# The second round's first chunk and its logits ahead of the border's third score unit on TensorE

### What is the reference?

```python
# attention of layer 0: 16 heads of width 8
scores = norm * einsum('hbqk,hbnk->hbqn', Q, K)
attn = softmax(scores, axis=-1)
...
# expert network of layer 0
for _ in range(LOOPS):                      # LOOPS = 2
    zn = _rmsnorm(z, norm_w)
    x = zn.reshape(T, D)
    combine = _combine_weights(x, w_macro, w_micro)   # logits, softmax, top k
    h = silu(einsum('td,efd->tef', x, w1))            # 8 experts of 256
    y = einsum('tef,edf->ted', h, w2)
    mixed = einsum('ted,te->td', y, combine)
    z = z + mixed.reshape(B, S, D)
```

### Which lines change?

On TensorE, the last of the units of point C0 + 2 (`behind`) is issued at point C0 + 3, and the logits move from point C0 + 2 to behind the first chunk of the second round. The order in a batch's border goes from transposes, logits, units one, two and three, chunk 0, unit four to transposes, units one and two, chunk 0, logits, unit three, unit four. `x_order` follows: chunk 0 now takes the bank that the logits had, chunk 1 waits until ScalarE has read chunk 0, and chunk 2 until VectorE has read the logits. The two calls of `late` with 18.5 and 18.75 issue nothing, as no place in the tables has such a value. The programs of the other engines keep their order.

```diff
+BORDER_UNITS = 1
...
         for loop in range(LOOPS):
-            x_order += [("zT", loop, 0), ("lg", loop, 0)] if loop else []
+            x_order += [("zT", loop, 0)] if loop else []
             for c in range(C0):
                 x_order.append(("u", loop, c))
+                if loop and c == 0:
+                    x_order.append(("lg", loop, 0))
...
                     if c is not None:
                         chunk(loop, c)
+                        if loop and c == 0:
+                            bank_free("lg", 1, 0)
+                            e.wait_ge(w.xT_ok, of.xT_ok + 2)
+                            logits(x_of("lg", 1, 0), w.lg_ps)
...
-                    elif q == C0 + 2:
-                        bank_free("lg", 1, 0)
-                        e.wait_ge(w.xT_ok, of.xT_ok + 2)
-                        logits(x_of("lg", 1, 0), w.lg_ps)
-                    for n in range(UNITS):
-                        if (UNIT_AT if b else UNIT_FIRST)[n] == q:
+                    if q == C0 + 3:
+                        if b:
+                            late(b - 1, C0 + 2.5, PE_AT)
+                        for n in behind:
+                            unit(n)
+                        if b:
+                            late(b - 1, C0 + 2.75, PE_AT)
+                    places = [n for n in range(UNITS) if (UNIT_AT if b else UNIT_FIRST)[n] == q]
+                    behind = places[len(places) - BORDER_UNITS:] if q == C0 + 2 else []
+                    for n in places:
+                        if n not in behind:
                             unit(n)
                     if b:
                         late(b - 1, q, PE_AT)
```

### What does the profiler show before the change?

One profiled execution on the slowest core, in us unless ns is written; L12 is line 12 of the kernel. 1 busy time (PEld: TensorE's weight loads), 2 busy tenths in 40 slices (PEclk: granted clock), 3 DMA queues, 4 the chain that ended last, 5 costly groups with the idle time before them and its releaser, 6 DMA issues.

```text
span 1214.3 us, 19100 instructions
## 1 busy us (share of the span) xinstructions
PE 1116.9 (92%) x7002; PEld 727.8 (60%) x7002; DVE 859.2 (71%) x1903; ACT 772.6 (64%) x1450; POOL 411.5 (34%) x347
## 2 busy tenths in 40 slices
PE   6989999999999999999999999999999999999867
PEld 4654466745767267763768446674576826776256
DVE  8776589566995579864895658956699557975174
ACT  3447775576745866477654777557674586646854
POOL 4212052521553143621535205252155314351043
PEclk9989998999999999999989999899999999989978
DMA  5100200011000110002000020001100011000000
GB/s 212 38 2 2 81 10 2 1 38 54 10 2 10 51 41 1 3 11 72 18 1 3 11 80 10 3 1 37 55 10 2 10 49 35 1 2 12 1 1 9
DMA packets 21572, 30.10 MB, mean 25 GB/s; under 512 B 2628, under 2 KB 17349, under 8 KB 21221
## 3 DMA queue, kind: packets, MB, share of 16 engines
q1 hardware_dynamic: 21480, 28.89, 7.4%
HBM read 20.07 MB, written 8.81 MB: 24 GB/s over the span
## 4 chain that ended last, share of the span: by engine, by line
PE 65%; ACT 19%; DVE 12%; issue 3%; POOL 2%; ACTq 0%; POOLq 0%; DVEq 0%
PE ps_u L621 16%; ACT probs L913 8%; PE ps_u L721 6%; PE ps_u L416 5%; PE ps_s L637 4%; PE ps_s L653 4%; PE ps_u L417 4%; PE ps_u L420 4%; DVE smax L1391 3%; PE ps_m L381 3%; ACT part_y L881 2%; PE ps_m L557 2%; PE ps_y L557 2%; DVE z L1416 2%; DVE inv L1334 2%
## 5 line engine op out<-in xcount | busy, mean ns | idle before, releaser
L1391 DVE TENSOR_REDUCE smax<-ps_s 128x2 f32<-128x1024 f32 x256 | 305.3, 1218 | 63.9 <-PE ps_s L637 61.6
L913 ACT ACTIVATE probs<-ps_s 128x1024 f32<-128x1024 f32 x256 | 245.3, 1024 | 42.7 <-PE ps_s L653 42.1
L621 PEld LDWEIGHTS ps_u<-w_sb,hid 128*128 128x128 f32 x2048 | 243.6, 192 | 32.8 <-ACT hid L897 20.0
L621 PE MATMUL ps_u<-w_sb,hid 128*128 128x128 f32 x2048 | 252.5, 277 | 7.2 <-ACT hid L897 6.5
L897 ACT ACTIVATE hid<-ps_u 128x512 f32<-128x512 f32 x256 | 151.3, 598 | 137.2 <-PE ps_u L420 134.6
L976 POOL TENSOR_TENSOR z<-z,part_y 128x512 f32<-128x512 f32 x96 | 128.7, 1340 | 207.4 <-ACT part_y L881 206.4
L881 ACT ACTIVATE part_y<-ps_u,cw 128x128 f32<-128x128 f32 x384 | 109.4, 370 | 89.1 <-PE ps_u L621 83.7
L721 PE MATMUL ps_u<-probs,v_aug 128*32 128x512 f32 x1024 | 136.4, 604 | 13.2 <-ACT probs L913 7.1
L416 PE MATMUL ps_u<-x_hi,w_hi 128*128 128x512 f32 x256 | 131.7, 514 | 6.6 <-ACT hid L897 3.2
L637 PE MATMUL ps_s<-k_st,q_st 64*128 64x512 bf16 x512 | 94.3, 404 | 11.0 <-DVE smax L1391 10.6
L417 PE MATMUL ps_u<-x_hi,w_lo 128*128 128x512 f32 x256 | 104.2, 407 | 0.0
(11 more groups left out here) (292 smaller groups left out, 1876.8 us busy)
## 6 DMA issues: line engine op xcount, KB each, us to landing
scr_q<-work SPq DMA_DIRECT2D x8, 384.0 KB, 2.8
scr_k<-work SPq DMA_DIRECT2D x8, 384.0 KB, 2.5
q_st<-scr_q SPq DMA_DIRECT2D x32, 96.0 KB
k_st<-scr_k SPq DMA_DIRECT2D x32, 96.0 KB
x_next<-in_x SPq DMA_DIRECT2D x8, 256.0 KB, 2.9
q_st<-scr_q SPq DMA_DIRECT2D x32, 64.0 KB
k_st<-scr_k SPq DMA_DIRECT2D x32, 64.0 KB
out<-outb SPq DMA_DIRECT2D x8, 256.0 KB, 2.9
```

Source lines behind the costliest of these rows:

```text
L621: i = e.matmul(bank[:, t * P:(t + 1) * P], hid[:, m % RING, t * P:(t + 1) * P], w2_sb[:, m, :], start=c == 0, stop=c == 1)
L913: a(probs[:, v % 2, 2 * pair:2 * pair + 2, :], ps_s[:, 2 * pair:2 * pair + 2, :], ACT.Exp, scale=float(HD) ** -0.5).then_inc(w.p_ok, 1)
L1391: e.tensor_reduce(smax[:, t, first:first + 3:2], ps_s[:, bank:bank + 2, :], AX.X, ALU.max).then_inc(w.max_ok, 1)
```

### What were the times without the change?

| | before |
|---|---|
| median of 3 runs, us | 1216.68 (1216.55 to 1219.03) |
| profiled execution, us | 1216.38 |
| its span in the profile, us | 1214.3 |
| mean granted TensorE clock | 0.969 |
| PE busy, share of the span | 92% |
| PEld (weight loads) | 60% |
| DVE | 71% |
| ACT | 64% |
| POOL | 34% |
| chain that ended last | PE 65%, ACT 19%, DVE 12%, issue 3%, POOL 2% |

### What did the forecast say?

VectorE's maxima, for which TensorE waits, were taken to bound the border. Six borders at 1.4 us, one at 0.35 and the first batch at about 0.8 make 9.5; a tenth absorbed leaves 8.5: 1208.2 us, range 1202.5 to 1214.5.

### Did it help?

Run time went down by 0.6%.

The change made the kernel faster: 1210.46 us (1208.67 to 1211.74, 5 runs) against 1216.68 us (1216.24 to 1219.03, 5 runs); the ratio is 0.994, with a 95% interval of 0.9927 to 0.9954.

The account below looks back on a forecast made before the run.

Parts of the forecast that it names:

- That the chunk and the logits fill the wait, and that the maxima start as soon as x is split: Last batch's border: chunk and logits fill TensorE's 1.11 us wait; VectorE's maxima start at 1061.9 instead of 1062.23.
- That the expert product starts 1.4 us earlier in a border with a low clock, and 0.35 us earlier at full clock: Behind unit four: expert product at 1064.8 instead of 1066.17 at clock 0.50; only 0.35 us gained at clock 1.00.
- That 1.4 us reach the end in six borders: Six borders with the lower clock each shorten the whole time by 1.4 us, before about a tenth is absorbed.
- a tenth off for VectorE's later results: About a tenth of the summed 9.5 us gain is absorbed by VectorE's later results, leaving 8.5 us.
- That the clock might stay full in some borders and bring more: The filled wait may keep TensorE's clock from falling in some borders; six like the fourth batch's end near 1204 us.
- The rival: Wait only moves behind unit three, clock low in every border; about 1 us more in seven, 1221 us; slower 0.08.
- The forecast of 1204 us: End time if six borders ran like the fourth batch's, which had a granted clock of 1.00.
- The first batch: forecast to gain 0.8 us: The first batch's share of the summed gain, taken as about 0.8 us.
- The forecast of 8.5 us: Whole kernel: total gain left of 9.5 us after about a tenth is absorbed, giving 1208.2 us.

Follow-up runs that it names:

- the changed kernel without the ten products: The changed kernel minus the ten products that nothing reads ahead of the transposes (WARM 10 to 0); 1217.46 us, ratio 0.9992 to the kernel before.

### Why the time fell as forecast, and where the reasons were off

**The main cause.** TensorE stands still less while it waits for VectorE's maxima, and its granted clock then falls less often and for a shorter time. In the borders of batches 2 to 8 the time at 1.2 GHz fell from 33.6 us to 10.1 us, and this is worth 5 to 6 of the 8.5 us that the change saves between the second border and the eighth. The number that shows it: four products that nothing reads, put into the wait of the unchanged kernel, kept the clock full in five of seven borders and took 5.3 us off the same piece, without any work being done earlier. These pieces are from one profiled execution of each kernel; the medians agree, as the filler alone gave a ratio of 0.9959 and the whole change 0.994. The remaining 3 us are the order's own gain, about 0.5 us in each of six intervals.

**The interval against the clock.** With the old order a batch took 142.9 us from border to border where the clock stayed at 1.00, 143.8 and 144.1 us with 3.4 us at the low clock, and 144.6 to 145.3 us with 6.7 us. With the new order it took 142.5 us at the full clock, and 143.4 and 143.6 us with 3.4 us at the low one. So 3.4 us at half the clock cost about 1 us, and what the order adds at an equal clock is 0.4 to 0.5 us (at the full clock 142.9 against 142.5 us; with 3.4 us low the means are 143.9 and 143.5 us, of two intervals each).

**That the chunk and the logits fill the wait, and that the maxima start as soon as x is split: right.** The 1.11 us ahead of unit three and VectorE's 0.35 us are gone, and 0.65 us stand ahead of unit four.

**That the expert product starts 1.4 us earlier in a border with a low clock, and 0.35 us earlier at full clock: right in place, near in size.** In the last batch it starts 4.73 us after the copy to xT instead of 6.16 us, 1.4 us earlier. At full clock, in the fourth batch, it was 4.52 us (488.91 - 484.39) instead of 5.04 us (488.38 - 483.34), 0.52 us earlier.

**That 1.4 us reach the end in six borders: wrong. This is the step that failed.** The sum took the low clock as a given in six borders, multiplied a local gain by six and took a tenth off for VectorE's later results. But most of the local gain is given back: with 3.4 us at the low clock in both kernels the interval was 0.4 us shorter. Where the gain goes is seen at full clock, within a few microseconds. The transposes of the maxima, some 5 us further on in TensorE's timeline, wait for VectorE in both kernels. The kernel before, then the changed one, in the fourth batch:

```profile
492.44 0.38 PE L381 MATMUL ps_u<-ident_b,mp 128*24 128x128 bf16 x4 [0.29 <-DVE mp L1403]
```

```profile
493.51 0.38 PE L384 MATMUL ps_u<-ident_b,mp 128*24 128x128 bf16 x4 [0.82 <-DVE mp L1415]
```

With the copies to xT at 483.3 and 484.4 us both stand 9.1 us behind it: the wait has grown by what TensorE had won. VectorE, which had started its maxima 0.4 us sooner, lost that to GpSimd. Its small subtraction for the second round's router (128 x 16 elements) took 1.13 us instead of 0.67 us, and ended as GpSimd's product ended, at 489.93 + 1.28 = 491.21 us. The changed kernel:

```profile
490.11 1.13 DVE L1182 TENSOR_TENSOR ld<-lg,lm 128x16 f32<-128x16 f32 x1
491.17 0.18 DVE L1183 TENSOR_TENSOR ld<-lg,lm 128x32 f32<-128x32 f32 x1
```

```profile
489.93 1.28 POOL L1015 TENSOR_TENSOR ws<-mem,probs 128x512 f32<-128x512 f32 x1
```

In the kernel before it was the same pair with another overlap, 489.50 + 0.67 = 490.17 us against 488.86 + 1.28 = 490.14 us:

```profile
489.50 0.67 DVE L1170 TENSOR_TENSOR ld<-lg,lm 128x16 f32<-128x16 f32 x1
```

```profile
488.86 1.28 POOL L1003 TENSOR_TENSOR ws<-mem,probs 128x512 f32<-128x512 f32 x1
```

GpSimd's product starts 5.5 us after the copy to xT in both kernels, so a subtraction that starts earlier only waits longer. The Trainium skill (SBUF — State Buffer, "SBUF: two separate sides") says that VectorE instructions with two SBUF inputs and GpSimd instructions take a shared port pair as an exclusive lock; the two ends, within 0.03 us of each other in both traces, agree with it.

What came through at full clock came later, and by the same pair. TensorE's expert product, 0.52 us earlier, lets GpSimd's next sum of expert outputs start earlier as well, and this sum holds up a product of VectorE on the way to the combine weights. The kernel before, in its fourth batch, on VectorE and GpSimd:

```profile
494.04 1.19 DVE L1185 SCALAR_TENSOR_TENSOR le<-lt,ld 128x48 f32<-128x48 f32 x1
```

```profile
493.89 1.28 POOL L1023 TENSOR_TENSOR mix<-mix,hT 128x512 f32<-128x512 f32 x1 [3.75 <-ACT hT L850]
```

and the changed kernel in its fourth batch:

```profile
494.43 1.31 POOL L1035 TENSOR_TENSOR mix<-mix,hT 128x512 f32<-128x512 f32 x1 [3.22 <-ACT hT L862]
...
495.12 0.68 DVE L1197 SCALAR_TENSOR_TENSOR le<-lt,ld 128x48 f32<-128x48 f32 x1
```

GpSimd's sum starts 10.6 us after the copy to xT before and 10.0 us after it now, VectorE's product 10.7 us after it in both, and it takes 1.19 us before and 0.68 us now; each time it ends within 0.06 us of GpSimd's end. The combine weights come 0.5 us earlier, ScalarE's weighting of the first expert with them, and 16 us behind the copy a wait of TensorE for ScalarE is gone:

```profile
500.01 2.05 PE L621 MATMUL ps_u<-w_sb,hid 128*128 128x128 f32 x16 [0.29 <-ACT hid L897]
```

```profile
643.10 2.01 PE L624 MATMUL ps_u<-w_sb,hid 128*128 128x128 f32 x16
```

The first is 16.7 us behind its copy (483.3 us), the second, in the fifth batch, 16.2 us behind its own (626.9 us). At full clock the interval follows this one instruction: it took 1.19 us at 142.9 us (before), 1.18 us at 142.9 us (filler in the wait), 1.10 us at 142.9 us (the chunk ahead of unit three alone), 0.68 us at 142.5 us (the whole change) and 0.73 us with units one and two ahead of the logits alone, at 142.5 us in one interval and, unexplained, at 142.8 us in the next. In the borders with a low clock it took 0.21 us in both kernels, as GpSimd's sum came only after it; by what path the 0.4 us of order reach the next border there was not traced.

**That the clock might stay full in some borders and bring more: right, and it was the main thing, not the extra.** Four of seven borders kept it, and the other three were low for 3.4 us each. The rival, a low clock in every border and for longer because the wait only moves behind the third unit, did not come, although 0.65 us of waiting did stand there. The forecast of 1204 us with the full clock in six more borders had no loss in the first batch in it.

**The first batch: forecast to gain 0.8 us, and it lost 1.1 us.** The first border came 1.7 us later (65.52 against 63.85 us), where both kernels have the same order of work: the first input landed 0.3 us later, and the clock was low for 3.4 us twice instead of once, the first time from 27.7 us on. From there to the second border it took 131.9 us instead of 130.8 us, with 10.2 us at the low clock in both. TensorE waited 1.16 us for VectorE at the transposes of the maxima in the first batch, where it had waited 0.17 us. With the old order in the first batch alone, but the new turns of the banks, this interval was 132.3 us, with 3.4 us more at the low clock. The kernels side by side say more: the interval was 130.9 us with the filler and with units one and two ahead of the logits alone, and 132.1 us with the chunk ahead of unit three alone. So in one execution of each the loss goes with the chunk's new place or the new turns of the banks, and the earlier units do not cause it; how much of it is a longer low clock isn't settled.

**How the sum came out right.** Between the profiled executions the difference is 7.5 us: 1.7 and 1.1 us lost up to the second border, 8.5 us gained up to the eighth, 1.8 us behind it. The forecast of 8.5 us was made of six times a local gain that mostly is not kept; the measured 6.2 us between the medians are mostly clock. Two errors of opposite sign lie in it, the order's gain taken too high and the clock's left out of the sum, so that the forecast time came out near is in part luck.

**Which part of the change does it.** Either is enough. Units one and two ahead of the logits alone gave a ratio of 0.9911, the chunk ahead of unit three alone 0.9926, both together 0.994, and the 95% intervals of the three overlap. The 0.5 us of order comes with the units ahead of the logits: with them alone an interval at full clock was 142.5 or 142.8 us, with the chunk alone and with the filler 142.9 us. From the second border to the eighth the whole change is still the shortest, 856.9 us against 858.7 us with the units alone and 860.0 us with the chunk alone. The units alone are ahead in the total, by 2.7 us between the profiled executions; 2.6 us of this already stand at the first border, up to which both do the same work in the same order, so the pair does not show that moving the chunk does harm.

**What stays open.** Why the clock falls in one border and not in the next. The same program did both, border after border: with the chunk alone ahead of unit three, the third border was low for 6.7 us and the fourth not at all. The total of low time does not follow the busy time of TensorE around the border either. In the 8 us around the copy to xT, at a border with full clock, PE was busy for 5.36 us before, 5.51 us with the chunk alone, 5.77 us with the units alone, 5.89 us with the whole change and 6.47 us with the filler; the low time of the seven borders was 33.6, 13.4, 16.8, 10.1 and 13.4 us. The Trainium skill (TensorE: Matmul & The Clock Gate, "What's actually happening") has the array at 2.4 or 1.2 GHz by how busy it has been recently, and calls the number of slow products at a kernel's start "run-variable". The two levels, 1.00 and 0.50, agree with the traces here; the change from one border to the next is what these traces show, with 3.4 us or 6.7 us or nothing at the low clock.

### What carries over to other kernels?

Before multiplying a local gain by the number of stages, look for the next instruction on the same engine that waits for another one: a gain in front of it is lost unless that engine gains too. Where short waits of TensorE are followed by low-clock stretches, sort the stages by granted clock and compare those at full clock first; the difference between stages of one kernel gives the price of the clock (here 1 us for 3.4 us), and a filler in the wait tells how much of a gain is clock. Try the parts of a reordering one by one, since here each half alone did as much as the whole, within the intervals. And compare totals piece by piece: up to 2.6 us of difference lay ahead of the first border, where nothing had been changed.

### What did the runs show of the hardware that was not expected?

VectorE instructions with 16 or 48 elements per partition took 0.7 to 1.2 us when they met a GpSimd instruction of 1.3 us, and ended with it, where the one with 48 took 0.21 us by itself; both the loss of the first 0.4 us and the gain of the later 0.5 us per batch went through such a pair. Half the clock for 3.4 us cost about 1 us of time and not 1.7 us. A likely reason, which no run isolates, is that part of the slower products fell into waits that stood there anyway; and VectorE's product with 48 elements escaped GpSimd's sum in those borders. Runs of one kernel are longer the lower their mean clock: the 21 runs of the kernel before beside the experiments went from 1215.75 us at 0.970 to 1220.47 us at 0.964. Where neighbouring borders were low for 3.4 us each, the interval between them was nearly the same each time, even where the work differed: 143.3 to 143.4 us, after a first one of 143.6 us in two of them, in the changed kernel without the ten products, the one with the units alone, and the one with the old order in its first batch. With the ten products taken out, the changed kernel spread from 1209.85 to 1222.89 us.
